# Scores from two float32r parts with the two heads in separate row halves of the array

**Profile.** One profiled execution on the slowest core, in us unless ns is written; L12 is line 12 of the kernel. 1 busy time (PEld: TensorE's weight loads), 2 busy tenths in 40 slices (PEclk: granted clock), 3 DMA queues, 4 the chain that ended last, 5 costly groups with the idle time before them and its releaser, 6 DMA issues.

```text
span 978.9 us, 18148 instructions
## 1 busy us (share of the span) xinstructions
PE 953.3 (97%) x5212; PEld 361.5 (37%) x5212; DVE 794.0 (81%) x1493; ACT 660.0 (67%) x1363; POOL 159.9 (16%) x496
## 2 busy tenths in 40 slices
PE   6999989999999999999999999999999999998998
PEld 4666643333333333333333333333333333232565
DVE  5788799888888888888888888888888888871565
ACT  3565534777777777777777777777777777778442
POOL 7243320111111111111111111111111112111130
PEclk8999987999999999999999999999999999999999
DMA  3213220000000000000000000000000000000011
GB/s 95 68 47 109 68 66 20 19 20 20 20 20 20 20 19 19 19 20 24 22 23 22 19 19 19 19 19 19 19 19 19 19 19 20 1 2 1 22 32 33
DMA packets 28661, 26.78 MB, mean 27 GB/s; under 512 B 4048, under 2 KB 21712, under 8 KB 28624
## 3 DMA queue, kind: packets, MB, share of 16 engines
q1 hardware_dynamic: 27936, 25.73, 8.5%
q10 hardware_dynamic: 688, 0.59, 0.2%
HBM read 19.10 MB, written 6.82 MB: 26 GB/s over the span
## 4 chain that ended last, share of the span: by engine, by line
PE 90%; ACT 4%; DVE 4%; issue 1%; POOL 1%; DMA 0%; ACTq 0%; DVEq 0%
PE bank L943 26%; PE bank L931 24%; PE bank L899 22%; PE bank L850 4%; PE bank L839 3%; PE bank L840 3%; PE bank L963 2%; DVE mx L738 2%; ACT x_hat L497 1%; ACT probs L595 1%; PE bank L828 1%; PE bank L875 1%; PE bank L864 1%; PE bank L952 1%; PE bank L867 1%
## 5 line engine op out<-in xcount | busy, mean ns | idle before, releaser
L738 DVE TENSOR_REDUCE mx<-bank 128x1 f32<-128x512 f32 x1024 | 635.3, 683 | 96.8 <-PE bank L899 92.9
L595 ACT ACTIVATE probs<-bank 128x512 f32<-128x512 f32 x1024 | 535.0, 602 | 178.7 <-PE bank L931 178.5
L899 PE MATMUL bank<-k_op,q_op 96*128 96x512 bf16 x1024 | 393.7, 387 | 3.5 <-DVE mx L738 3.5
L931 PE MATMUL bank<-q_op,k_op 99*128 99x512 bf16 x1024 | 387.4, 382 | 3.4 <-ACT probs L595 3.4
L943 PE MATMUL bank<-probs,v 128*32 128x512 f32 x2048 | 272.7, 605 | 0.1
L931 PEld LDWEIGHTS bank<-q_op,k_op 99*128 99x128 bf16 x1024 | 99.2, 98 | 266.4 <-ACT probs L595 162.2
L899 PEld LDWEIGHTS bank<-k_op,q_op 96*128 96x128 bf16 x1024 | 100.3, 98 | 117.5 <-DVE mx L738 55.5
L651 DVE SCALAR_TENSOR_TENSOR gated<-th,bank 128x512 f32<-128x512 f32 x48 | 34.9, 728 | 51.4 <-ACT th L523 51.1
L943 PEld LDWEIGHTS bank<-probs,v 128*32 128x32 f32 x2048 | 40.3, 108 | 91.5 <-ACT probs L595 89.0
L523 ACT ACTIVATE th<-bank 128x512 f32<-128x512 f32 x48 | 28.6, 595 | 47.3 <-PE bank L840 47.1
L430 POOL TENSOR_TENSOR r_mix<-r_sum,omw 128x16 f32<-128x16 f32 x32 | 7.1, 223 | 300.3 <-DVE r_sum L768 300.3
(11 more groups left out here) (90 smaller groups left out, 485.1 us busy)
## 6 DMA issues: line engine op xcount, KB each, us to landing
q_op<-q_spill SPq DMA_DIRECT2D x64, 144.0 KB
k_op<-k_spill SPq DMA_DIRECT2D x96, 48.0 KB
q_spill<-q_p SPq DMA_DIRECT2D x8, 384.0 KB, 2.9
x_n<-x SPq DMA_DIRECT2D x8, 256.0 KB, 2.9
x_r<-x SPq DMA_DIRECT2D x8, 256.0 KB, 3.3
out<-out_c SPq DMA_DIRECT2D x8, 256.0 KB, 2.3
k_spill<-k_p SPq DMA_DIRECT2D x8, 192.0 KB, 3.2
q_op<-m_rows SPq DMA_DIRECT2D x32, 12.0 KB
```

The costliest lines, as they stand in the source:

```text
L595: act.activation(probs[:, i % 2, q, :], t_b[(4 * i + q) % 3][:, :], ACT.Exp, scale=SM_SCALE).then_inc(p_ready, 1)
L738: dve.tensor_reduce(mx[:, par, q // 2, st, q % 2:q % 2 + 1], a_b[n % 3][:, :], AX.X, ALU.max).then_inc(a_used, 1)
L899: mm(a_b[idx % 3][:, :], q_op[0:MAXROW, slot, g, P * st:P * st + P], k_op[0:MAXROW, slot, 512 * half:512 * half + 512], start=True, stop=T ...
L931: mm(t_b[idx % 3][:, :], k_op[0:MAXROW + PARTS, u, P * i:P * i + P], q_op[0:MAXROW + PARTS, u, g, 512 * half:512 * half + 512], start=True ...
```

**Starting point.**

| | us |
|---|---|
| Time, median of 3 runs | 980.62 |
| Lowest to highest | 979.93 to 981.55 |
| Span of the profiled execution (one execution on the one core) | 978.9 |
| TensorE busy in it | 953.3 (97%) |
| VectorE busy in it | 794.0 (81%) |
| ScalarE busy in it | 660.0 (67%) |
| GpSimd busy in it | 159.9 (16%) |

**Reference program.**

```python
x = x + 0.5 * ffn(layernorm(x))            # silu(h @ wg.T) * (h @ wu.T) @ wd.T, hidden 384
h = layernorm(x)
q, k, v = h @ Wq, h @ Wk, h @ Wv            # 128, 64, 64 columns; k, v shared by 2 query heads
probs = softmax(q4 @ k4.T / sqrt(8))        # per batch and head, 1024 x 1024
a_mem = (elu(q) @ memory) / (elu(q) @ memory_norm)
x = x + probs @ v4 * (1 - w) + a_mem * w    # w = sigmoid(memory_weight)
x = x + 0.5 * ffn(layernorm(x))
```

**Patch.** q and k are split into two float32 parts (the upper 12 significand bits by a mask, and the rest), and the four products of the parts take 36 rows. The second head's operand stands in partitions 64 to 99, the first one's in 0 to 35, each with its copy of k. The score products run in float32r over 37 rows (40 with the maximum). The turns are so ordered that a product for the probabilities and its neighbour for the maxima belong to different heads. In phase 1 both parts come from VectorE, and ScalarE's four copies a chunk are gone.

```diff
-PARTS = 3
+PARTS = 2
+HIGH_BITS = -4096
 QROWS = PARTS * PARTS * DH
-MAXROW = 96
+MPARTS = 3
+ROWTILE = 64
+MAXROW = QROWS + 1
+ALLROWS = MAXROW + MPARTS
...
-        q_op = sb("q_op", [P, SLOTS, GROUP, S], bf16)
-        k_op = sb("k_op", [P, SLOTS, S], bf16)
+        q_op = sb("q_op", [P, SLOTS, S], f32r)
+        k_op = sb("k_op", [P, SLOTS, S], f32r)
...
                 for g in range(GROUP):
+                    rows = slice(ROWTILE * g, ROWTILE * g + QROWS)
                     v = q_spill[bass.ds(J * (GROUP * DH) + g * DH, DH), :, :]
-                    sp.dma_start(q_op[0:QROWS, slot, g, :],
-                                 bass.AP(v.tensor, v.offset, [[0, PARTS], [S, R], [1, S]])).then_inc(loaded[slot], 16)
-                for a in range(PARTS):
-                    v = k_spill[bass.ds(J * DH, DH), a, :]
-                    sp.dma_start(k_op[R * a:R * a + R, slot, :],
-                                 bass.AP(v.tensor, v.offset, [[PARTS * S, DH], [0, PARTS], [1, S]])
+                    sp.dma_start(q_words[rows, slot, :],
+                                 bass.AP(v.tensor, v.offset, [[0, PARTS], [S, DH * PARTS], [1, S]])
                                  ).then_inc(loaded[slot], 16)
+                    for a in range(PARTS):
+                        part = slice(ROWTILE * g + a * DH * PARTS, ROWTILE * g + (a + 1) * DH * PARTS)
+                        v = k_spill[bass.ds(J * DH, DH), a, :]
+                        sp.dma_start(k_words[part, slot, :],
+                                     bass.AP(v.tensor, v.offset, [[PARTS * S, DH], [0, PARTS], [1, S]])
+                                     ).then_inc(loaded[slot], 16)
...
-                act.activation(q_p[:, h, 0, :], q_b[:, :], ACT.Copy).then_inc(q1_done, 1)
-                act.activation(k_p[:, h, 0, :], k_b[0:KV, :], ACT.Copy).then_inc(k1_done, 1)
...
-                act.activation(q_p[:, h, 1, :], q_r[:, :], ACT.Copy).then_inc(q2_done, 1)
-                act.activation(k_p[:, h, 1, :], k_r[:, :], ACT.Copy).then_inc(k2_done, 1)
...
+                dve.tensor_scalar(q_p[:, h, 0, :].bitcast(i32), q_b[:, :].bitcast(i32), HIGH_BITS, None,
+                                  ALU.bitwise_and).then_inc(q_high, 1)
+                dve.tensor_scalar(k_p[:, h, 0, :].bitcast(i32), k_b[0:KV, :].bitcast(i32), HIGH_BITS, None,
+                                  ALU.bitwise_and).then_inc(k_high, 1)
+                dve.tensor_tensor(q_p[:, h, 1, :], q_b[:, :], q_p[:, h, 0, :], ALU.subtract).then_inc(q_low, 1)
+                dve.tensor_tensor(k_p[:, h, 1, :], k_b[0:KV, :], k_p[:, h, 0, :], ALU.subtract).then_inc(k_low, 1)
...
-                g, half = q // 2, q % 2
-                mm(a_b[idx % 3][:, :], q_op[0:MAXROW, slot, g, P * st:P * st + P],
-                   k_op[0:MAXROW, slot, 512 * half:512 * half + 512], start=True, stop=True).then_inc(a_ready, 1)
+                g, half = 1 - q // 2, q % 2
+                rows = slice(ROWTILE * g, ROWTILE * g + MAXROW)
+                mm(a_b[idx % 3][:, :], q_op[rows, slot, P * st:P * st + P],
+                   k_op[rows, slot, 512 * half:512 * half + 512], start=True, stop=True).then_inc(a_ready, 1)
...
                 g, half = q // 2, q % 2
-                mm(t_b[idx % 3][:, :], k_op[0:MAXROW + PARTS, u, P * i:P * i + P],
-                   q_op[0:MAXROW + PARTS, u, g, 512 * half:512 * half + 512], start=True, stop=True
+                rows = slice(ROWTILE * g, ROWTILE * g + ALLROWS)
+                mm(t_b[idx % 3][:, :], k_op[rows, u, P * i:P * i + P],
+                   q_op[rows, u, 512 * half:512 * half + 512], start=True, stop=True
                    ).then_inc(t_ready, 1)
```

More of the change, by code:

```diff
@@ L45 @@
 VPAD = 32
-MCOLS = GROUP * PARTS * TILES
+MCOLS = GROUP * MPARTS * TILES
 def build(nc, x, wq, wk, wv, memory, memory_norm, memory_weight, wg_t, wu_t, wd_t, out):
     f32, bf16, i32 = mybir.dt.float32, mybir.dt.bfloat16, mybir.dt.int32
+    f32r = mybir.dt.float32r
     ALU, ACT, AX = mybir.AluOpType, mybir.ActivationFunctionType, mybir.AxisListType
-    q_spill = nc.dram_tensor("q_spill", [PAIRS * GROUP * DH, PARTS, S], bf16, kind="Internal").ap()
-    k_spill = nc.dram_tensor("k_spill", [PAIRS * DH, PARTS, S], bf16, kind="Internal").ap()
+    q_spill = nc.dram_tensor("q_spill", [PAIRS * GROUP * DH, PARTS, S], f32, kind="Internal").ap()
+    k_spill = nc.dram_tensor("k_spill", [PAIRS * DH, PARTS, S], f32, kind="Internal").ap()
     x_rows = x.rearrange("b (t p) d -> p (b t) d", p=P)
@@ L100, in build @@
         xn_t = sb("xn_t", [P, CH])
-        q_p = sb("q_p", [P, 2, PARTS, CH], bf16)
-        k_p = sb("k_p", [KV, 2, PARTS, CH], bf16)
-        q_r, k_r = sb("q_r", [P, CH]), sb("k_r", [KV, CH])
+        q_p = sb("q_p", [P, 2, PARTS, CH])
+        k_p = sb("k_p", [KV, 2, PARTS, CH])
         q_neg, q_exp, q_elu = sb("q_neg", [P, CH]), sb("q_exp", [P, CH]), sb("q_elu", [P, CH])
@@ L108, in build @@
         xm = sb("xm", [P, PAIRS, TILES, GROUP * DH])
-        q_op = sb("q_op", [P, SLOTS, GROUP, S], bf16)
-        k_op = sb("k_op", [P, SLOTS, S], bf16)
+        q_op = sb("q_op", [P, SLOTS, S], f32r)
+        k_op = sb("k_op", [P, SLOTS, S], f32r)
+        q_words, k_words = q_op[:, :, :].bitcast(f32), k_op[:, :, :].bitcast(f32)
         mx = sb("mx", [P, 2, GROUP, TILES, 2])
@@ L114, in build @@
         m_neg, m_res = sb("m_neg", [P, GROUP, TILES]), sb("m_res", [P, GROUP, TILES])
-        m_parts = sb("m_parts", [P, 2, PARTS, GROUP, TILES], bf16)
-        m_rows = sb("m_rows", [MCOLS, 2, P], bf16)
+        m_parts = sb("m_parts", [P, 2, GROUP, MPARTS, TILES], bf16)
+        m_rows = sb("m_rows", [MCOLS, 2, P])
         probs = sb("probs", [P, 2, 2 * GROUP, 512])
@@ L149, in build @@
         q_ps, k_ps, v_ps, v_sb = sem("q_ps"), sem("k_ps"), sem("v_ps"), sem("v_sb")
-        q1_done, q_res, q2_done, q3_done = sem("q1_done"), sem("q_res"), sem("q2_done"), sem("q3_done")
-        k1_done, k_res, k2_done, k3_done = sem("k1_done"), sem("k_res"), sem("k2_done"), sem("k3_done")
+        q_high, q_low, k_high, k_low = sem("q_high"), sem("q_low"), sem("k_high"), sem("k_low")
         q_min, q_expd, q_elud, am_ps = sem("q_min"), sem("q_expd"), sem("q_elud"), sem("am_ps")
@@ L164, in build @@
         AHEAD_CHUNK = {0: (0, 0), 1: (0, 1), 3: (1, 0)}
-        LOADS = GROUP + PARTS
+        LOADS = GROUP * (1 + PARTS)
         block = ctx.enter_context(nc.Block())
@@ L247, in load_pair @@
             def load_pair(J, slot):
-                R = DH * PARTS
                 for g in range(GROUP):
+                    rows = slice(ROWTILE * g, ROWTILE * g + QROWS)
                     v = q_spill[bass.ds(J * (GROUP * DH) + g * DH, DH), :, :]
-                    sp.dma_start(q_op[0:QROWS, slot, g, :],
-                                 bass.AP(v.tensor, v.offset, [[0, PARTS], [S, R], [1, S]])).then_inc(loaded[slot], 16)
-                for a in range(PARTS):
-                    v = k_spill[bass.ds(J * DH, DH), a, :]
-                    sp.dma_start(k_op[R * a:R * a + R, slot, :],
-                                 bass.AP(v.tensor, v.offset, [[PARTS * S, DH], [0, PARTS], [1, S]])
-                                 ).then_inc(loaded[slot], 16)
+                    sp.dma_start(q_words[rows, slot, :],
+                                 bass.AP(v.tensor, v.offset, [[0, PARTS], [S, DH * PARTS], [1, S]])
+                                 ).then_inc(loaded[slot], 16)
+                    for a in range(PARTS):
[4 more added lines that the diff above has]
+                                     ).then_inc(loaded[slot], 16)
             def spill(pair, h):
-                sp.wait_ge(q3_done, at(2, pair, h + 1))
+                sp.wait_ge(q_low, at(2, pair, h + 1))
                 sp.dma_start(q_spill[bass.ds(pair * P, P), :, h * CH:(h + 1) * CH],
                              q_p[:, h, :, :]).then_inc(spilled[h], 16)
-                sp.wait_ge(k3_done, at(2, pair, h + 1))
+                sp.wait_ge(k_low, at(2, pair, h + 1))
                 sp.dma_start(k_spill[bass.ds(pair * KV, KV), :, h * CH:(h + 1) * CH],
@@ L293, in _ @@
                 if c == CHUNKS - 2:
-                    sp.wait_ge(op_set, 3)
+                    sp.wait_ge(op_set, 2)
                     for h in range(2):
@@ L306, in m_to_operand @@
                 sp.wait_ge(m_sb, at(1, K, 1))
-                sp.dma_start(q_op[MAXROW:MAXROW + PARTS, slot, :, :].rearrange("a g (t p) -> a (g t) p", p=P),
-                             m_rows[:, par, :]).then_inc(m_in, 16)
+                for g in range(GROUP):
+                    rows = slice(ROWTILE * g + MAXROW, ROWTILE * g + ALLROWS)
+                    sp.dma_start(q_words[rows, slot, :].rearrange("a (t p) -> a t p", p=P),
+                                 m_rows[MPARTS * TILES * g:MPARTS * TILES * (g + 1), par, :]).then_inc(m_in, 16)
             m_to_operand(0, 0, 0)
@@ L340, in constant_rows @@
             def constant_rows():
[L343 to L346, removed]
```

(63 more changed lines are left out.)

1 line of the change is left out of this document (removed).

**After the run.** New time over old: 1.1015, so slower.

The changed kernel takes 1080.28 us (median of 4 runs, 1072.49 to 1088.48) against 980.38 us before. The ratio is 1.1015, with a 95% interval of 1.0976 to 1.1054, so it is 10% slower. Kernels whose clock falls scatter from one execution to the next, by up to 9% in the experiments, as the low stretches differ in length; intervals rest on the undisturbed executions, and stretches and counts are those of the one profiled execution.

What follows compares the result with a forecast made beforehand. The prediction took TensorE to bound the attention, with VectorE setting the pace after the change. From 980.6 us it took 70 for the tiles and 2 for phase 1, giving about 908 us, range 880 to 980.

Steps and rivals of the forecast that it cites:

- TensorE bounds the attention, with a tile of 2.85 us: Attention: TensorE takes about 700 of 979 us; a tile is 1.0 us of value products plus 1.8 us of score products.
- A float32r product streams in the time of a bfloat16 one, and neighbours in different halves run together: Attention score products: 512 columns in 0.22 us, two neighbours at once, so eight take 0.9 us and TensorE 1.9 a tile.
- VectorE then sets the pace at 2.57 us a tile, which saves 70 us: Attention: VectorE's 2.48 us of maxima plus small operations and gaps sets the tile, saving 0.28 us on about 250 tiles.
- The clock may fall once TensorE has pauses: Attention: a risk to the gain; the granted clock was 0.50, its lower level, where VectorE set the pace.
- The strongest way to slower is a float32r product that takes twice as long: Attention: doubled product time, partly overlapping halves, low clock for stretches; 0.5 us more a tile, 1,100 us; slower had chance 0.15.
- Phase 1 gains at most 2 us from the copies taken off ScalarE: Phase 1, ahead of the attention: four fewer ScalarE copies a chunk, worth 2 us at most.

**Why the prediction was wrong.**

The main cause of the measured outcome is TensorE's granted clock. It fell to 1.2 GHz for 292 of the 835 us of the attention, in which the kernel before never lost it, and a tile takes 4.29 us there on average and 2.89 us at 2.4 GHz. Two things bring the falls about.

- **A pause that has nothing to do with the scores.** The change removes ScalarE's copies in the first stage, and so moves ScalarE's attention loop by 32 instructions. At each of its turns instructions are then fetched again, and TensorE stands still for 1.4 to 1.7 us. With 32 idle instructions put in ahead of the loop, the changed kernel took 1012.3 us in place of 1080.3: 68 of the 100 us. In the kernel before, the same displacement alone cost 7 us (988.0 us), because there the clock held. So some 60 of the 68 us arise from the pauses and the new products together.
- **Products of few rows.** In the kernel before with that displacement, cutting the score products from 96 and 99 rows to 32 and 35 and changing nothing else gave 1764.9 us, with the clock low nearly throughout. bfloat16 products of 33 and 36 rows lost the clock at every turn of the loop as well (1039.1 us), so the number type alone isn't the reason. With ScalarE's loop in its place the changed kernel still had the low clock up to 201 us (the kernel before up to 159 us) and from 826 to 904 us. Its first 32 tiles and its last 32 took 43 us more than those of the kernel before, while the 192 between them gained 17: that leaves most of its 32 us over the kernel before. Whether the clock answers to the few rows, to the weight loads of 0.1 us that they left uncovered in the run of 1764.9 us, or in the changed kernel also to its waits within the tile, stays open.

The Trainium skill, "TensorE: Matmul & The Clock Gate", Part 1, says that the clock's default is the low level and that activity releases it. The traces agree in that it fell behind pauses, if only of 1.4 to 1.7 us and not behind each, but a stream of products with no gap over 0.45 us in it lost the clock too (1764.9 us). The Trainium skill, "Runtime: NRT & Kernel Launch", Instruction fetch mechanics, says that a taken branch to a target outside what is loaded forces a fetch before execution goes on. The trace agrees: a fetch at the turn of the loop, and ScalarE late by over a microsecond. It gives blocks of 16 KB; the blocks fetched here in that queue were of 8 KB.

Point by point:

- *TensorE bounds the attention, with a tile of 2.85 us.* Right: VectorE and ScalarE kept their times a piece and waited for TensorE before and after. The attention was put at about 700 us and took 746, as the mean of its tiles was 2.93 us.
- *A float32r product streams in the time of a bfloat16 one, and neighbours in different halves run together.* Nearly right. Neighbours start within 0.01 us of each other. But pairs follow at 0.34 and 0.23 us, not 0.22, with weight loads of 0.18 us in float32r; in bfloat16, with loads of 0.09 us, the same layout has pairs at 0.22 us and a tile of 2.52 us in place of 2.74.
- *VectorE then sets the pace at 2.57 us a tile, which saves 70 us.* Mis-sized. The tile was 2.74 us at full clock, and in the stretch that the clock left alone (192 tiles, with ScalarE's loop in its place) the mean was 2.84 us against 2.93 before: 0.09 us a tile, or 23 us in all. The forecast set the demands of the engines side by side and left out the cycle between them. From the first product's start to its bank being free are 1.19 us (its 0.5 us, and an exponential of 0.6), the fourth pair takes 0.56 us behind that, and then the value products take 0.99 us in which no score product is written: 2.74 us together. The waits say so: 0.2 us for an exponential in most tiles, with ScalarE's share of the chain of waits up from 4 to 12%. This cycle is read from the trace; with the value products put ahead of the fourth pair the tile stayed at 2.74 us, but three pairs still followed them, so that run didn't test it.
- *The clock may fall once TensorE has pauses.* This was named as a risk and given the wrong weight: it was to eat part of a gain of 70 us, and it cost over 80 us, far more than the gain that there was. The step that failed was to draw the forecast's range from the full clock alone, though a row showed the clock at 0.50 where TensorE was paced by VectorE, and the change was meant to bring just that about.
- *The strongest way to slower is a float32r product that takes twice as long.* Wrong in the two conditions that it put first: no product took twice as long, and neighbours started together. The low stretches of the clock, which it added as a third, were the cause. Its price of 1,100 us was near the measured 1,080 by luck.
- *Phase 1 gains at most 2 us from the copies taken off ScalarE.* It gained nothing: the first tile starts at 160.0 us against 159.1. And those copies were what displaced the loop, which no term of the sum had.

**What to carry to other kernels.**

Price a change to TensorE's products at both clock levels: one that streams fewer rows, or leaves pauses, can lose a clock that the old stream held, and with 4.2 in place of 2.7 us a tile that outweighs most savings. When a kernel with loops changes, compare the counts of fetched instructions and look at the turns of the loops; an edit far ahead of a loop can move it, and a few idle instructions put it back. Before trusting "the next engine sets the pace", follow one buffer round its cycle: with three banks, a pair could not start before the exponential three products back.

**What the runs showed of the hardware.**

- Moving ScalarE's loop of 274 instructions by 32 or 96 instructions decides whether 24 or 25 blocks of 8 KB are fetched again in its turns (42 or 43 fetches in place of 18), at 1.1 to 1.7 us of TensorE's time a turn.
- The clock, once low, stayed there for 75 to 79 us after a pause of 1.5 us, with TensorE shown busy all the time (in the changed kernel, behind three pauses of five). In the kernel before with its loop displaced, no pause of 1.1 to 1.4 us made it fall.
- bfloat16 products of 96 and 99 rows that follow each other in the same rows start 0.22 us apart, those of 32 and 35 rows 0.32 us apart at full clock and 0.54 at the lower one. The Trainium skill, "TensorE: Matmul & The Clock Gate", Part 3, says that a weight load overlaps a running product only if it is for other rows. The products of 32 and 35 rows agree. Those of 96 and 99 rows don't, and neither do bfloat16 products of 33 and 36 rows, which also followed at 0.22 us.
- In the kernels whose neighbours were of the same head, two products for the probabilities started 0.01 us apart with one for the maxima between them in the program: TensorE started a product of the other row half out of program order (inferred from the lines, as the trace doesn't name the head).
- Float32r weight loads of 33 and 36 rows took 217 ns on average over both clock levels (0.18 us at the full one), bfloat16 loads of 96 and 99 rows 98 ns, nearly all at the full one.
